# First attention: exponents kept in PSUM, divided on the way to SBUF, heads made already turned; first query weights moved to another load queue

### What is the reference?

```python
def _L0_xattn_ref(q, kv, Wq, Wk, Wv, Wo, bo):      # 16 heads of 64, q 128 x 128, kv 77 x 64
    scale = HEAD_DIM ** (-0.5)
    qh = (q @ Wq).reshape(B, N, NUM_HEADS, HEAD_DIM).transpose(0, 2, 1, 3)
    kh = (kv @ Wk).reshape(B, M, NUM_HEADS, HEAD_DIM).transpose(0, 2, 1, 3)
    vh = (kv @ Wv).reshape(B, M, NUM_HEADS, HEAD_DIM).transpose(0, 2, 1, 3)
    scores = jnp.einsum('bhnd,bhmd->bhnm', qh, kh) * scale
    attn = jax.nn.softmax(scores, axis=-1)
    out = jnp.einsum('bhnm,bhmd->bhnd', attn, vh)
    return out.transpose(0, 2, 1, 3).reshape(B, N, INNER) @ Wo + bo
...
x = x + jnp.tanh(g_xattn[0]) * _L0_xattn_ref(_layernorm(x, axis=-1), ctx_512, ...)
x = x + jnp.tanh(g_ffn[0]) * _L0_ffn_ref(_layernorm(x, axis=-1), ...)      # six layers
```

### What does the change do?

The exponents stay in PSUM: ScalarE writes them over the scores and sums each head's row as it goes. VectorE inverts these totals and multiplies on the way to SBUF, so the tiles that TensorE turns are already divided. The values become the stationary operand and the turned probabilities the moving one, so the heads come out turned; the transpose of the heads and ScalarE's copy of it are gone in this block, and VectorE copies the turned heads to SBUF. VectorE also takes the copies of the queries from ScalarE. The scores of this block rotate over three banks instead of two. The order of the steps is a new one. The first half of the query weights moves from ScalarE's queue to SyncE's, behind the key weights and ahead of the value weights; the second half stays on ScalarE's queue and is now its third load.

```diff
--- before.py
+++ after.py
@@ -115,28 +115,27 @@
 FIRST_PLAN = {
 
     "turn_tokens": (4750,),
-    "project_keys": (6300, 7156),
-    "project_values": (9614, 11509),
-    "project": (8400, 10228, 11081, 12000, 13091, 13538, 14672, 15935),
-    "mask": (11294, 12620, 13304, 14457, 14927, 16148, 17379, 18610),
-    "scores": (11295, 12621, 13305, 14458, 14928, 16149, 17380, 18611),
-    "transpose_probs": (12835, 14244, 15186, 16363, 17594, 18825, 19776, 21073),
-    "weigh_values": (13816, 15400, 16631, 17862, 19093, 20324, 21556, 22787),
-    "transpose_heads": (15828, 17273, 18290, 19521, 20966, 22154, 23215, 24018),
-    "output": (17059, 18397, 20752, 21287, 22261, 23322, 24125, 24713),
+    "project_keys": (7400, 8256),
+    "project_values": (11555, 12864),
+    "project": (9600, 10014, 10871, 11127, 13120, 14443, 14871, 15898),
+    "mask": (10656, 11340, 12464, 13972, 14656, 15683, 16687, 17691),
+    "scores": (10657, 11341, 12465, 13973, 14657, 15684, 16688, 17692),
+    "transpose_probs": (14187, 15150, 16154, 17158, 18162, 19071, 20003, 20911),
+    "weigh_values": (15364, 16368, 17372, 18376, 19312, 20248, 21184, 22121),
+    "output": (16902, 17906, 18696, 19632, 20568, 21504, 22441, 23057),
     "copy_input": (5123,),
-    "copy_keys": (7433, 8289),
-    "copy_values": (11187, 12725),
-    "copy_qk": (9934, 11679, 11871, 13216, 14126, 15036, 16122, 17836),
-    "exponent": (12221, 13666, 14298, 15384, 16466, 17204, 18395, 19626),
-    "copy_probs": (13388, 14758, 15844, 16926, 18116, 19347, 20256, 21554),
-    "copy_heads": (16294, 17664, 18855, 20534, 21832, 22527, 23588, 24391),
-    "gates": (19026,),
-    "copy_odd_keys": (7433, 12096),
-    "minimum": (11871, 13197, 13881, 15034, 15504, 16725, 17956, 19187),
-    "invert_sums": (14511, 16095, 17326, 18557, 19788, 21019, 22251, 23482),
-    "divide_heads": (14724, 16308, 17539, 18770, 20001, 21232, 22464, 23695),
-    "bias": (23893,),
+    "copy_keys": (8533, 9389),
+    "copy_values": (12970, 14230),
+    "exponent": (11583, 12267, 13576, 15000, 15932, 16913, 17917, 18921),
+    "copy_probs": (14722, 15654, 16634, 17638, 18642, 19575, 20483, 21392),
+    "gates": (20761,),
+    "copy_odd_keys": (8533, 9389),
+    "copy_queries": (10334, 10548, 12142, 12340, 14293, 15019, 15459, 16778),
+    "minimum": (11233, 11917, 13226, 14568, 15233, 16400, 17404, 18408),
+    "invert_totals": (12538, 13451, 14491, 15769, 16701, 17682, 18686, 19690),
+    "scale_probs": (13528, 13753, 14793, 16175, 17179, 18183, 19187, 20123),
+    "copy_turned": (15977, 16981, 17985, 18989, 19925, 20861, 21797, 22734),
+    "bias": (21061,),
 }
 SECOND_PLAN = {
 
@@ -273,7 +272,7 @@
 
         ctx_t = sb("ctx_t", [P, CTX])
         head_keys_a = sb("head_keys_a", [P, H // GH, GH, CTX])
-        values_a = sb("values_a", [CTX, H, HD + 1])
+        values_a = sb("values_a", [CTX, H, HD])
         keys_c = sb("keys_c", [P, CTX])
         head_keys_c = sb("head_keys_c", [P, H, CTX])
         values_c = sb("values_c", [CTX, H, HC + 1])
...
@@ -358,7 +358,7 @@
 
             if 0 < blk < LAST:
                 return LOCAL_BANKS[name][g]
-            return {"project": QK + g % 2, "project_values": PT + g, "scores": S + g % 2, "transpose_probs": (PT, QK + 1)[g % 2 if blk else 0],
+            return {"project": QK + g % 2, "project_values": PT + g, "scores": (S, S + 1, T)[g % 3] if blk == 0 else S + g % 2, "transpose_probs": (PT, QK + 1)[g % 2 if blk else 0],
                     "weigh_values": (PV, T)[g % 2 if blk else 0], "transpose_heads": T}[name]
 
         def heads_at(blk, g):
@@ -402,6 +402,7 @@
 
             load(resid[:], t["x"], loaded["x"])
             load(wkv_a[0:CD, 0:INNER], t["wkv_a"][:, 0:INNER], loaded["ctx"])
+            load(wqo_a[:, 0, 0:HALF], t["wqo_a"][:, 0:HALF], loaded["wq_a"])
             load(wkv_a[0:CD, INNER:2 * INNER], t["wkv_a"][:, INNER:2 * INNER], loaded["wv_a"])
             load(wqo_a[:, 1, :], t["wqo_a"][:, INNER:2 * INNER], loaded["wo_a"])
             load(row[:], t["row"].partition_broadcast(P), loaded["row"])
@@ -563,7 +564,10 @@
                     bank_read(blk, "scores", g)
                     pe.matmul(ps[:, bank(blk, "scores", g), 0:GH * P], ident16[:], mask16[:], start=True, stop=False)
                     return
-                if n >= 2:
+                if blk == 0:
+                    if g >= 3:
+                        pe.wait_ge(o_sb, g - 2)
+                elif n >= 2:
                     pe.wait_ge(p_sb, GH * (n - 1))
 
             def scores(blk, g):
@@ -599,30 +603,44 @@
                 else:
 
                     pe.wait_ge(va_sb, 1)
+                if blk == 0:
+                    pe.wait_ge(o_sb, n + 1)
                 for h in range(GH):
-                    pe.wait_ge(p_sb, GH * n + h + 1)
+                    if blk > 0:
+                        pe.wait_ge(p_sb, GH * n + h + 1)
                     tr = pe.transpose(ps[0:keys, bank(blk, "transpose_probs", g), h * P:h * P + P], probs[:, n % 2, h, 0:keys], ident)
                 tr.then_inc(pt_ps, 1)
 
+            def weigh_first(g):
+
+                pe.wait_ge(pt_sb, g + 1)
+                if g == 0:
+                    pe.wait_ge(va_sb, 2)
+                if g >= 1:
+                    pe.wait_ge(ht_sb, g)
+                for h in range(GH):
+                    mm = pe.matmul(ps[HD * h:HD * h + HD, bank(0, "weigh_values", g), 0:P], values_a[:, GH * g + h, :],
+                                   probs_t[0:CTX, g % 2, h, :], start=True, stop=True)
+                mm.then_inc(pv_ps, 1)
+
             def weigh_values(blk, g):
+                if blk == 0:
+                    weigh_first(g)
+                    return
                 n, keys = G * blk + g, KEYS[blk]
                 width = (HC if blk == LAST else HD) + 1
                 pe.wait_ge(pt_sb, n + 1)
-                if 0 < blk < LAST:
+                if blk < LAST:
                     bank_read(blk, "weigh_values", g)
-                elif blk == LAST:
+                    if blk == 1 and g == 0:
+                        pe.wait_ge(ones_sb, 2)
+                    pe.wait_ge(v_sb, VB * (blk - 1) + GH * g // VH + 1)
+                else:
                     if g >= 2:
                         pe.wait_ge(o_sb, n - 1)
-                elif n >= 1:
-                    pe.wait_ge(o_sb, n)
-                if blk == 0 and g == 0:
-                    pe.wait_ge(va_sb, 2)
-                    pe.wait_ge(ones_sb, 4)
-                elif 0 < blk < LAST:
-                    pe.wait_ge(v_sb, VB * (blk - 1) + GH * g // VH + 1)
-                elif blk == LAST and g == 0:
-                    pe.wait_ge(vc_sb, 1)
-                source = values_a if blk == 0 else values_c if blk == LAST else values
+                    if g == 0:
+                        pe.wait_ge(vc_sb, 1)
+                source = values_c if blk == LAST else values
                 for h in range(GH):
                     mm = pe.matmul(ps[:, bank(blk, "weigh_values", g), h * width:(h + 1) * width], probs_t[0:keys, n % 2, h, :],
                                    source[0:keys, GH * g + h, :], start=True, stop=True)
@@ -633,10 +651,8 @@
                 if blk == LAST and g < G - 1:
                     return
                 pe.wait_ge(o_sb, n + 1)
-                if 0 < blk < LAST:
+                if blk < LAST:
                     bank_read(blk, "transpose_heads", g)
-                elif blk == 0 and n > 0:
-                    pe.wait_ge(ht_sb, n)
                 pe.transpose(heads_at(blk, g), heads_c[:] if blk == LAST else heads_out[:, n % 2, :], ident)\
                     .then_inc(ht_ps, 1)
 
...
@@ -843,7 +858,7 @@
             def copy_values(blk, b):
                 if blk == 0:
                     act.wait_ge(va_ps, b + 1)
-                    act.activation(values_a[:, VH * b:VH * b + VH, 0:HD],
+                    act.activation(values_a[:, VH * b:VH * b + VH, :],
                                    ps[0:CTX, PT + b, :].rearrange("p (h d) -> p h d", h=VH), ACT.Copy).then_inc(va_sb, 1)
                     return
                 act.wait_ge(vp_ps, VB * (blk - 1) + b + 1)
@@ -860,10 +875,6 @@
                 act.wait_ge(t_ps, n + 1)
                 if n >= 2:
                     act.wait_ge(s_ps, n - 1)
-                if blk == 0:
-                    act.activation(queries_t[:, n % 2, :], ps[:, QK + g % 2, 0:P], ACT.Copy, scale=-HD ** -0.5)\
-                       .then_inc(t_sb, 1)
-                    return
                 if n == G:
                     act.wait_ge(zero_sb, 2)
                 act.activation(queries_t[:, n % 2, :], ps[:, bank(blk, "transpose_qk", g), 0:P], ACT.Copy)
@@ -875,10 +886,14 @@
             def exponent(blk, g):
                 n, keys = G * blk + g, KEYS[blk]
                 act.wait_ge(mn_sb, n + 1)
-                if n >= 2:
+                if n >= 2 and blk > 0:
                     act.wait_ge(pt_ps, n - 1)
                 for h in range(GH):
```

(47 more changed lines are left out.)

### What did one profiled run look like?

One profiled execution on the slowest core, in us unless ns is written; L12 is line 12 of the kernel. 1 busy time (PEld: TensorE's weight loads), 2 busy tenths in 40 slices (PEclk: granted clock), 3 DMA queues, 4 the chain that ended last, 5 costly groups with the idle time before them and its releaser, 6 DMA issues.

```text
span 242.5 us, 5320 instructions; the slowest of 8 cores (240.6 to 242.5 us)
## 1 busy us (share of the span) xinstructions
PE 232.3 (96%) x1522; PEld 184.6 (76%) x1522; DVE 151.7 (63%) x518; ACT 160.1 (66%) x543; POOL 95.4 (39%) x118
## 2 busy tenths in 40 slices
PE   8699989999999999999999999999999998999996
PEld 2488556888569885898668995798758984959995
DVE  5145379754997459953797549964599543535342
ACT  2187359964999559975799659995699763832210
POOL 4036059600897019900596008930299000000000
DMA  6999999999306000430007000060000000000000
GB/s 116 224 292 298 323 339 324 333 335 325 145 25 252 3 1 1 129 133 3 3 0 259 3 0 3 25 237 3 0 4 0 3 0 3 1 1 3 0 3 11
DMA packets 5999, 25.25 MB, mean 104 GB/s; under 512 B 828, under 2 KB 2172, under 8 KB 5330
## 3 DMA queue, kind: packets, MB, share of 16 engines
q1 hardware_dynamic: 5458, 24.29, 30.7%
q10 hardware_dynamic: 512, 0.61, 1.4%
HBM read 24.83 MB, written 0.07 MB: 103 GB/s over the span
## 4 chain that ended last, share of the span: by engine, by line
PE 55%; issue 22%; DVE 9%; POOL 8%; DMA 4%; ACT 1%; ACTq 0%; DVEq 0%; POOLq 0%
PE ps L587 8%; PE ps L627 7%; PE ps L761 6%; POOL rnorm L986 4%; DMA wqo_a<-in_wqo_a 4%; PE ps L604 4%; PE ps L556 4%; PE ps L530 4%; PE ps L661 4%; PE ps L771 3%; PE ps L479 3%; POOL rot_cos L979 2%; DVE rot_sin L1098 2%; PE ps L640 2%; PE ps L724 2%
## 5 line engine op out<-in xcount | busy, mean ns | idle before, releaser
L986 POOL TENSOR_TENSOR rnorm<-sumsq,minus_half 128x4 f32<-128x4 f32 x48 | 51.1, 1067 | 32.6 <-DVE sumsq L1105 32.4
L882 ACT ACTIVATE probs<-ps,row_min 128x128 f32<-128x128 f32 (+1 forms) x128 | 37.8, 362 | 1.6 <-DVE row_min L1133 1.3
L1133 DVE TENSOR_REDUCE row_min<-ps 128x2 f32<-128x256 f32 (+1 forms) x64 | 25.0, 392 | 17.0 <-PE ps L587 15.4
L971 POOL TENSOR_TENSOR rstd<-moments,minus_half 128x1 f32<-128x1 f32 x10 | 5.6, 556 | 76.1 <-DVE moments L1175 48.9
L587 PE MATMUL ps<-keys_t,queries_t 128*128 128x256 f32 x96 | 31.0, 404 | 0.0
L979 POOL TENSOR_TENSOR rot_cos<-rot_cos,rot_sin 128x256 f32<-128x256 f32 x42 | 30.3, 728 | 0.0
L530 PE MATMUL ps<-wqkv,x_shift_t 128*128 128x256 f32 x96 | 27.2, 386 | 0.2 <-DVE half_gate L1072 0.2
L872 ACT ACTIVATE keys_t<-ps 64x128 f32<-64x128 f32 x96 | 25.8, 269 | 0.6
L890 ACT ACTIVATE probs_t<-ps 128x256 f32<-128x256 f32 (+1 forms) x64 | 23.3, 383 | 3.8 <-PE ps L604 2.5
L627 PE MATMUL ps<-values,probs_t 128*128 128x65 f32 x192 | 25.8, 267 | 0.0
L627 PEld LDWEIGHTS ps<-values,probs_t 128*128 128x128 f32 x192 | 25.2, 191 | 0.7
(11 more groups left out here) (169 smaller groups left out, 451.4 us busy)
## 6 DMA issues: line engine op xcount, KB each, us to landing
wqkv<-in_wqkv SPq DMA_DIRECT2D x5, 1536.0 KB, 26.2
wqkv<-in_experts SPq DMA_DIRECT2D x8, 768.0 KB, 6.3
wo_w<-in_wo_w SPq DMA_DIRECT2D x6, 853.0 KB, 18.7
wqkv<-in_wqkv SPq DMA_DIRECT2D x2, 512.0 KB, 12.1
w_full<-in_w_full SPq DMA_DIRECT2D x6, 128.0 KB, 25.7
row<-in_row SPq DMA_DIRECT2D x1, 578.0 KB, 12.0
wkv_a<-in_wkv_a SPq DMA_DIRECT2D x2, 256.0 KB, 5.4
wqo_a<-in_wqo_a ACTq DMA_DIRECT2D x2, 256.0 KB, 10.6
```

Of the source, the lines that this page charges most:

```text
L882: act.activation(probs[:, n % 2, h, 0:keys], found, ACT.Exp, bias=row_min[:, n % 2, h:h + 1], scale=-1.0).then_inc(p_sb, 1)
L986: pool.tensor_tensor(rnorm[:, m % 2], sumsq[:, m % 2], minus_half[:], ALU.pow).then_inc(rn_sb, 1)
L1133: dve.tensor_reduce(row_min[:, n % 2], found, AX.X, ALU.min).then_inc(mn_sb, 1)
```

### How fast was the old version?

| | |
|---|---|
| time, median of 3 runs | 245.55 us (245.29 to 246.57) |
| profiled execution: its own time / span of the slowest core | 244.42 us / 242.5 us |
| spans of the 8 cores | 240.6 to 242.5 us |
| granted TensorE clock | 1.0 of full speed (0.999 to 1.0) |
| busy over the span | PE 96%, PEld 76%, DVE 63%, ACT 66%, POOL 39% |
| first attention from its first query matmul to its end, 11.6 to 28.1 us: busy | PE 16.19, PEld 13.75, DVE 6.97, ACT 11.65, POOL 5.79 us |
| the same stretch: DMA engines busy | 0.99, moving 295 GB/s |

### Faster or slower?

The edit saved 1.1% of the run time.

| | before | after |
|---|---|---|
| time, median | 245.59 us (245.29 to 246.57, 4 runs) | 241.89 us (241.80 to 242.24, 4 runs) |
| ratio after / before, 95% interval | | 0.989 (0.9841 to 0.9939) |
| profiled execution: its own time / slowest span | 244.42 / 242.5 us | 242.24 / 240.4 us |
| granted TensorE clock, all cores of the profiled execution | 0.999 to 1.0 | 1.0 |

The time fell by 3.7 us, the profiled spans only by 2.1 us. The difference is taken up with the experiments.

A forecast was written before the change was run, and what follows sets the result against it. The prediction took the first attention to be bounded by the query-weight load and the one bank of products with the values; 1.8 + 2.4 - 1.1 + 1.0 = 4.1 us off 245.55 gives 241.4 us, range 239.9 to 243.2 us.

The forecast's parts named there:

- Step 1: Start of first attention: query weights land earlier on SyncE's queue, first query matmul at 9.5 to 10.1 us, 1.8 us gained.
- Step 2: Ahead of the first product with the values: longer chain through reciprocal and division delays it, about 1.1 us lost.
- Step 3: Loop over groups in first attention: products' one bank frees sooner, period 1.36 to about 1.0 us, 2.4 us gained.
- Step 4: Tail of first attention, last product's start to last output matmul: from 1.97 to 1.0 us, 1.0 us gained.
- The later stages move forward whole: Everything after the first attention: unchanged, and should move forward whole.

### Why the prediction came out right, and which of its steps were wrong

**The main cause of the measured 3.7 us has two parts.** The first: TensorE has less to do in the first attention. Its own work sets the pace there, and from the first query matmul to the end of the attention a core that does not wait for weights takes 15.43 instead of 16.54 us. Within that, the stretch from the first product with the values fell from 12.0 to 9.6 us on every core, but at least 1.3 us of it were paid ahead of that product. The second: in the executions of the change TensorE no longer stands still for its first query weights. Before, the first query matmul came between 9.2 and 11.6 us, depending on the core; after, between 8.5 and 9.8 us. Where a core waited, TensorE in some executions then ran at half clock for some 3 us, and the kernel's time is that of its slowest core.

**How the 3.7 us divide.** Only one execution of the old kernel beside the change has its clocks on record: it had full clock and took 244.42 us, against 241.89 us for the change, whose four executions all had every core at 0.999 or more. The other four took 245.29 to 246.57 us. In later runs on one chip the old kernel took 242.87 to 244.04 us in 9 executions without a core at lowered clock and 245.10 to 246.12 us in 12 with one, so those four probably had one. At full clock the change is worth less than 3.7 us: 2.5 us by that one execution; 243.5 - 241.9 = 1.6 us by the median of the 9; and 1.3 us on another chip, where two executions of the old kernel (243.18 and 243.55 us) ran beside two of the changed one with only its values projected from other weights (241.74 and 242.31 us). The rest, 1.2 to 2.4 us, goes with the late start of a waiting core and the clock that fell after it. This division is inferred. That the lowered clock follows the gap is shown: with the gap filled by nine more warming matmuls, none of 12 executions had a core below 0.999, and all took 244.15 to 244.88 us.

**Step 1, the query weights land earlier: right for these executions.** The forecast put the first query matmul at 9.5 to 10.1 us; it came at 9.43 us on the slowest core. It also said that later value weights might hold up their projection. They did on two of eight cores (0.65 us on the slowest). The new place is no guarantee: in the four profiled kernels with this load order, one core of 32 still waited for the query weights, 1.5 us (7 of 24 in three with the old order). With the load moved and nothing else changed, every core waited 0.6 to 2.1 us for the value weights instead, and there was no gain: cores at full clock had a median span of 241.35 us, where those of the old kernel beside them had 240.5. In the old order of steps the value projection comes straight after the first query matmul, in the new order after four of them and two score matmuls. The move pays only with the new order. With only the load put back to its old queue, the residual came at 24.2 to 25.2 us on seven cores, as in the change, and at 27.8 us on the eighth, which had waited 1.4 us for the query weights; the two executions without a lower clock late in the program took 244.31 and 244.45 us.

**Step 2, the first product comes 1.1 us later because the chain through reciprocal and division is longer: about the right size, not for that reason.** First query matmul to first product grew from 4.55 to 5.84 us on cores without waits for weights, 1.3 us. TensorE waited in it only 0.2 us, for the first copy of the queries. The rest is work: the new order puts one projection, two scores and one turning of probabilities more ahead of the first product, 0.22 + 0.53 + 0.22 = 1.0 us at the old kernel's rates. Those steps are then missing behind it. With the waits for weights the slowest cores took 4.55 and 6.7 us, so the 2.2 us of earlier start gave only 0.08 us at the first product.

**Step 3, the group's period falls by 0.35 us because one bank frees sooner, 2.4 us: the step that failed, in mechanism and size.** From first to last product it fell from 9.53 to 8.04 us, 1.5 us, and part of that are the steps done ahead. What sets the pace is TensorE's own work. A middle group with its scores takes 1.27 us in both kernels. One added matmul of 0.22 us per group in the old kernel, seven of them in the stretch from first product to the end of the attention, lengthened it by 1.2 of 1.5 us; a bank-bound loop would have swallowed them. The trace had shown it: over the whole attention TensorE waited 0.3 us for the division. An interval that equals the sum of a loop's latencies is no proof that the loop sets it, when the engine shows no idle time. Both limits were close here: with one full-width product and two copies the bank did become the limit, the period grew to 1.45 us and the stretch went back to 12.0 us. And in the last groups of both kernels TensorE is kept going by warming matmuls, so there the chain between the engines may count; no run tests that.

What made TensorE's work smaller, from start to start of its steps, in the stretch from first product to last output matmul, which fell from 11.50 to 9.17 us: the eight turnings of the heads went (1.0 us in all), the products take 0.37 us per group instead of 0.39 to 0.65 (0.7 us), one pair of warming matmuls went (0.3 us), and the steps done ahead are missing here (1.0 us), though not in the whole. Against that, the steps behind the half-width products take longer: from end to end scores 0.46 us instead of the old kernel's 0.26 and output 0.42 instead of 0.22. Even with the wait for the division saved, this gives 0.7 us back. The stall belongs to the half-width products: with one full-width product in their place, the scores behind it start 0.26 us ahead of the next step, where they start 0.36 us ahead in the changed kernel. The Trainium skill, TensorEngine Tiling (Array Packing), section Key Properties, says that changing the tiling mode, not just the tile, drains TensorE; the 0.2 us per group, with the weight load starting only when the products end, agrees with that. The third bank for the scores and the query copies on VectorE were not run apart.

**Step 4, the tail falls by 1.0 us: right mechanism, a little too large.** Last product to last output matmul went from 1.97 to 1.13 us, 0.84 us.

**The later stages move forward whole: not quite.** From the end of the attention to the end of the program every core took 214.6 to 214.7 us instead of 214.3 to 214.5. Most of the difference comes at one VectorE step in the fourth local layer, and its cause is open.

**Not in the forecast: the granted clock.** In the profiles of four kernels, one core in each waited 1.4, 1.5, 2.0 or 2.2 us for weights and then had a granted clock of 0.70, 0.58, 0.61 or 0.57 between 12 and 16 us, a mix of the two levels of 2.4 and 1.2 GHz. From first query matmul to the end of the attention such a core took 1.4 to 1.7 us more than a core at full clock in the same kernel, its wait for weights left out. The Trainium skill, TensorE: Matmul & The Clock Gate, section HAM oscillation — how this bites in real kernels, describes this pattern for longer waits: a wait for a load, after which the next matmuls start at half rate. The case agrees in these four cores and not in six others, which waited 1.6 to 2.2 us and kept full clock, among them the slowest core of the old kernel's profile with 2.05 us.

**Why the number came out close.** Between the two profiled executions, both at full clock, the slowest core gained 2.2 us at the start, 1.5 in the period and 0.8 in the tail, and lost 2.1 ahead of the first product and 0.4 in the later stages: the spans differ by 2.1 us, where the forecast had summed up to 4.1. The medians differ by 3.7 us because most executions of the old kernel beside the change were slower than the profiled one, by the lowered clock if the later runs are a guide. So the forecast of 241.4 us met 241.9 us by luck: a gain that it did not know stood in for the overrated period and the underrated loss.

**What stays open.** How the 3.7 us divide exactly in the first comparison; why some cores keep full clock behind a wait of 2 us and others do not; how much of the 0.2 us stall is paid ahead of the half-width products and how much behind; and why one step of the fourth layer comes later.

### What carries over to other kernels?

Before a period is put down to a bank or a buffer, look at the idle time of the busiest engine: if it shows none, and no filler matmuls hide it, its own instructions are the limit, and removing them is what pays. Look at a whole stage and not at one stretch of it: a stretch also gets shorter when its steps are moved ahead of it. In a program whose time is that of the slowest of eight cores, a load that lands at a spread of times is worth removing even if the typical core hardly waits, the more so where TensorE stands still for it. Moving one load forward moves another back, so look at which step in the engine's order needs the next one.

### What did the runs show of the hardware?

- TensorE still for 1.4 to 2.2 us was followed on four profiled cores by a granted clock of 0.57 to 0.70 between 12 and 16 us; six other cores with waits of 1.6 to 2.2 us kept full clock. Executions of the old kernel with a core at a mean clock of 0.992 to 0.993 took 245.83 us in the median, those without 243.53 us.
- The same load landed early or late by core: with the first half of the query weights on ScalarE's queue the first query matmul came between 9.2 and 11.6 us in one execution.
- Behind two products with 64 columns of weights each, the next step took 0.2 us longer than behind one with 128 columns or behind the old kernel's products (scores 0.46 and 0.26 us).
- Adding row sums to the exponents on ScalarE is not free. Each exponent is followed by an instruction of its own (changed kernel, timeline), and the two exponents start 0.30 us apart, 0.6 us per group; in the old kernel the step behind a group's two exponents started 0.4 to 0.5 us after the first of them (for one, 17.66 to 18.09 us):

```profile
17.77 0.28 ACT L894 ACTIVATE ps<-ps,row_min 128x77 f32<-128x77 f32 x1
...
17.98 0.19 ACT L894 ACTIVATION_READ_ACCUMULATOR ps<-ps,row_min 128x1 f32 x1
18.07 0.28 ACT L894 ACTIVATE ps<-ps,row_min 128x77 f32<-128x77 f32 x1
```

- VectorE's copy of 128 partitions x 128 took 0.29 us in the changed kernel, two copies of 64 x 128 took 0.59 us in the one with full-width products: half the partitions saved nothing.
